# Attention of a two-layer model: two heads side by side in 64-row tiles, causal select on POOL, stores in stack order

## Chip, cores and metric

The kernel runs on one core of a Trainium2 chip. The metric is the device time of one execution in microseconds; the median of three runs is given. The profile is that of one more execution, taken by the hardware profiler.

## What is computed

The input x is [16, 256, 128] (16 sequences, 256 tokens, 128 channels; 4096 tokens in all). Four blocks follow, each as `x = x + block(layernorm(x))`: a gated linear recurrence, a matrix product, a second recurrence of the RWKV kind, and this last one, the part that matters here:

```python
def _attn(x, ln_w, ln_b, conv_w, attn_w, proj_w, n_head):   # n_head = 16, D = C // n_head = 8
    h = _layernorm(x, ln_w, ln_b)
    ...                                                      # depthwise causal convolution of 3 taps over the tokens
    qkv = h @ attn_w
    q, k, v = jnp.split(qkv, 3, axis=-1)
    ...
    q = q * cos + _rotate_half(q) * sin
    k = k * cos + _rotate_half(k) * sin
    scores = jnp.einsum('bqhd,bkhd->bhqk', q, k) / jnp.sqrt(jnp.float32(D))
    causal = jnp.tril(jnp.ones((T, T), dtype=bool))
    scores = jnp.where(causal, scores, jnp.float32(-1e+30))
    p = jax.nn.softmax(scores, axis=-1)
    y = jnp.einsum('bhqk,bkhd->bqhd', p, v).reshape(B, T, C)
    return y @ proj_w
```

After it a mixture of four experts is added, each token going to the expert with the largest router logit (hidden width 512, SiLU gate).

## The kernel before

Tokens are worked on in 8 chunks of 512 (two sequences). Stages A, B, C and D are the first three blocks and the projections for the attention; `dense` writes out their steps by hand, each chunk some steps behind the one before, in one fixed order for each engine. Stages F and G (the attention's output product, the router) and the 38 expert blocks come after the attention. Every engine has its own program, and semaphores order them; an engine does its instructions in the order in which they are written.

**Precision by parts.** q and k are fp32, and the bf16 matmuls of the scores get them as sums of three bf16 parts (high, middle, low). In stage D, TensorE makes the products, VectorE multiplies with the rope tables (`rotations`, L930), POOL adds the two halves (`rotate`, L496), ScalarE and VectorE split off the high and middle parts (`split`, L663 and L666; `remainder`, L940) and POOL makes the low part (`low_parts`, L504). They stand in the tile `kq`, which shares Y's memory, and SP stores them to DRAM in `store_parts` (L377): per chunk and operand one DMA with three parts. `kq` has two buffers, and the split of a chunk waits for the store of the chunk two before.

**Stacks.** `load_stack` (L392) reads them back for one sequence: six slots of 8 partitions, head and token along the free dimension, so that a matmul over 48 partitions adds the six products of parts (Q_PART, K_PART) at once. Q's stack has, at rows 96 and 97, minus the row maximum as high and low bf16 part, and K's stack has ones there. There are 12 DMAs a sequence and four lanes. `first_stacks` loads the first four sequences during stage D, in SP's order between the stores; `other_stacks` and `max_rows` (L416) do the rest.

**Attention.** `run_steps` goes through the sequences, with a hardware loop around groups of steps. In step s TensorE interleaves three sequences: the first scores of sequence s, the maxima of s-1, and the turned scores and weighted values of s-2; of s-3 the last outputs are transposed. A step has six groups g:
- `scores(2g)` and `scores(2g+1)` (L1165): queries on the partitions. Four batches of four heads for queries 0 to 127 (128 keys) and eight batches of two heads for queries 128 to 255 (256 keys), into PSUM banks 0 and 1. Each batch begins with a matmul of the identity and `masks_b` that puts -1e30 above the diagonal. VectorE takes each batch's maxima (`maximum`, L960).
- `turned_scores(g)` (L1186): keys on the partitions, K's stack as the weights, so that the maximum is subtracted within the matmul. Six groups: (key block 0, four heads) twice, (key block 1, eight heads), and the same again. Two banks a group, with a mask product in each. ScalarE takes Exp of both banks into `Pt` (L701), two buffers.
- `weigh(g-1)` (L1205): fp32 matmuls with the values `Vx`, 32 output columns a head, four heads in the four 32-column tiles of the array, into bank 6.
- `turn_maxima` in group 0, `turn_outputs` in groups 2 and 4. ScalarE copies bank 6 (`yr`, L709) and VectorE divides by the sums (`normalise`, L967, L971). `minus_max` (L981, L983) makes the two parts of the negative maxima.

POOL has one piece of work per sequence here: `spread_values` (L527) copies the values into `Vx`, two buffers, after `weigh` of the sequence two before is done.

Of the kernel before, what the change touches and what calls it, by code (L numbers as in the profile page):

```python
# [41 lines left out]
MAX_ROW = 96  # L42
# [5 lines left out]
GROUPS = ((0, 0, 4), (0, 4, 4), (1, 0, 8), (0, 8, 4), (0, 12, 4), (1, 8, 8))  # L48
NG = len(GROUPS)
NS = 12  # L50
# [76 lines left out]

def dense(parts):
# [19 lines left out]
def model_kernel(nc, x_in, params_in, w_in, w_out, w_ffn, disha2, w_kvr, w_o, w_qk, w_v, w_proj,  # L148
# [3 lines left out]
    qk_dram = nc.dram_tensor("qk_parts", [2, 3, P, TOK], BF16, kind="Internal").ap()  # L152
# [5 lines left out]
    with ExitStack() as ctx:  # L158
# [6 lines left out]
        def signal(name, per=1):  # L165
# [32 lines left out]
        masks = sb("masks", [P, 2, P])  # L198
        masks_b = sb("masks_b", [P, 2, 4, P], BF16)
# [21 lines left out]
        QS = stack_q[:].bitcast(BF16).rearrange("p (l h t) -> p l h t", l=LANES, h=H)  # L221
# [3 lines left out]
        KS = stack_k[:].bitcast(BF16).rearrange("p (l h t) -> p l h t", l=LANES, h=H)  # L225
        Vx = sb("Vx", [P, 2, 2, H, 32])
        Pt = mix[:].rearrange("p u n t -> p (u n t)")[:, 0:2048].rearrange("p (u n) -> p u n", u=2)
        M = sb("M", [P, 2, 2, H])

        mp = hp[:].rearrange("p u s t -> p (u s t)").bitcast(BF16)[0:H, 0:LANES * 2 * T].rearrange(  # L230
            "h (l r t) -> h l r t", l=LANES, r=2)
# [78 lines left out]
        s_st = Lanes([sem(f"s_st{u}") for u in range(2)], 32)  # L310
        s_ldst = Lanes([sem(f"s_ldst{u}") for u in range(LANES)], 16 * 12)
        s_mrow = Lanes([sem(f"s_mrow{u}") for u in range(LANES)], 32)
# [3 lines left out]
        s_mp = signal("s_mp", 2)  # L316
        s_ST = signal("s_ST", NG)
        s_exp = signal("s_exp", NG)
        s_pv = signal("s_pv", NG)
# [46 lines left out]
        def _(sp):  # L366
# [19 lines left out]
            def load_stack(b, u, turn):  # L386
# [25 lines left out]
            def max_rows(b, u, turn):  # L412

                sp.wait_ge(s_mp.sem, s_mp.done(b))
                for r in range(2):
                    sp.dma_start(QS[MAX_ROW + r:MAX_ROW + r + 1, u, :, :], mp[:, u, r, :])\  # L416
                      .then_inc(s_mrow.sems[u], 16)
# [5 lines left out]
            in_turn(sp, B, [(0, other_stacks), (2, max_rows)], LANES)  # L423
# [29 lines left out]
        def _(pool):  # L453
            for s in (s_rv, s_dif, s_vx, s_full, s_res, s_lo, s_yC):
                s.start(pool)
            fills = ((ones[:], 1.0), (hp[:], 0.0), (stack_q[:], 0.0), (stack_k[:], 0.0), (Vx[:], 0.0),
                     (KS[MAX_ROW:MAX_ROW + 2, :, :, :], 1.0), (Vx[:, :, :, :, D:D + 1], 1.0))

# [72 lines left out]

            pool.wait_ge(s_v.sem, s_v.done(NCH - 1))
            in_turn(pool, B, [(0, spread_values)])
# [39 lines left out]
        def _(act):  # L573
            for s in (s_xsC, s_tap, s_res2, s_xT, s_actA, s_sig, s_hi, s_v, s_exp, s_yr, s_xTG, s_lg, s_hT, s_silu, s_gTc):
# [13 lines left out]
            def constants(c, u, turn):  # L588

                copies = [(masks_b[:, :, k, :], masks[:]) for k in range(4)]  # L590
# [102 lines left out]

            def attend(s, at, live):
                if not live(2):
                    return
# [703 lines left out]
```

## Time and profile before

| | us |
|---|---|
| median of 3 runs | 772.43 (771.95 to 772.93) |
| profiled execution, span from first to last instruction | 769.9 |
| PE busy | 561.3 (73%) |
| DVE busy | 445.5 (58%) |
| ACT busy | 311.8 (40%) |
| POOL busy | 254.5 (33%) |

The profile names TensorE PE (its weight loads PEld), VectorE DVE, ScalarE ACT, GpSimd POOL and SyncE SP. It gives for each engine the busy time, for each of 40 slices of the span the busy tenths, and groups instructions by line. The chain of waits is followed back from the last instruction: at each step to what released it. Its durations are net: the time from one piece to the next, while a single matmul's own duration covers its way through the array too. The attention stage lies between about 290 and 537 us.

### The profile page before, as it was taken

The page shows a single profiled execution, that of the slowest core. Times are in us where ns is not written, and L with a number is a line of the kernel's source. Part 1 is how long each engine was busy: PE and PEld are TensorE (multiplying, and loading weights), DVE is VectorE, ACT ScalarE, POOL GpSimd, SP SyncE. Part 2 cuts the span into 40 slices and gives each one's busy share as a digit, 9 for nine tenths or more (in the row PEclk, how much of TensorE's full clock was granted, in tenths as well). Part 3 has the DMA queues.
Part 4 walks back from the last instruction along what each step waited for, and adds up shares of the span by engine and source line. Part 5 has one row for each costly group of instructions (what it writes and reads, how often), then busy time and mean ns, then how long its engine had stood idle before and what let it go on. Part 6 is the DMA issues. An engine that isn't in the chain of part 4 may idle for free.

```text
span 769.9 us, 12947 instructions
## 1 busy us (share of the span) xinstructions
PE 561.3 (73%) x3944; PEld 362.7 (47%) x3979; DVE 445.5 (58%) x1149; ACT 311.8 (40%) x495; POOL 254.5 (33%) x257
## 2 busy tenths in 40 slices
PE   0766125576567557999999999997746499969993
PEld 0433124243333223666666666664635256636562
DVE  5676888899687558667667667641854112212221
ACT  1655002643335431455555555564212134424441
POOL 1343950463247652000000000000227767742322
PEclk9898558788978778899999999999955799979998
DMA  7000600000014651143343443203102222221110
GB/s 193 0 0 1 255 5 1 0 1 1 0 42 91 130 170 61 19 64 48 60 62 47 58 63 46 42 3 114 52 17 63 66 83 82 65 62 47 57 45 7
DMA packets 55463, 42.79 MB, mean 56 GB/s; under 512 B 6384, under 2 KB 52851, under 8 KB 54657
## 3 DMA queue, kind: packets, MB, share of 16 engines
q1 hardware_dynamic: 49568, 34.39, 20.2%
q0 software_dynamic: 3264, 6.32, 2.3%
q10 hardware_dynamic: 2592, 1.61, 0.7%
q8 instruction: 19, 0.31, 0.2%
q14 instruction: 20, 0.16, 0.1%
HBM read 24.44 MB, written 17.99 MB: 55 GB/s over the span
## 4 chain that ended last, share of the span: by engine, by line
PE 43%; issue 17%; DVE 14%; POOL 13%; ACT 7%; SPq 2%; DMA 2%; DVEq 1%; POOLq 0%; ACTq 0%
PE ps L1311 8%; PE ps L1215 6%; PE ps L1201 5%; PE ps L1327 4%; ACT mix L701 3%; PE ps L1181 3%; POOL XR L514 3%; POOL sorted_in L537 3%; POOL sorted_res L537 2%; PE ps L1225 2%; DVE xs L819 2%; PE ps L1107 2%; PE ps L1178 2%; POOL rv L496 2%; SPq L392 2%
## 5 line engine op out<-in xcount | busy, mean ns | idle before, releaser
L960 DVE TENSOR_REDUCE M<-ps 128x2 f32<-128x512 f32 (+1 forms) x192 | 129.4, 686 | 49.0 <-PE ps L1173 25.2
L701 ACT ACTIVATE mix<-ps 128x1024 f32<-128x1024 f32 x96 | 97.5, 1024 | 81.9 <-PE ps L1201 81.5
L1063 DVE TENSOR_TENSOR gv<-tr,ps 128x512 f32<-128x512 f32 x38 | 26.1, 687 | 115.8 <-ACT tr L737 115.8
L1311 PE MATMUL ps<-stack_q,stack_k 128*128 x152 | 80.4, 654 | 10.4 <-ACT stack_k L731 10.3
L1094 PE MATMUL ps<-ident,xs 128*128 128x128 f32 x128 | 24.6, 326 | 81.8 <-DVE xs L819 76.6
L527 POOL COPY Vx<-V 128x128 f32 (+1 forms) x32 | 8.4, 294 | 210.7 <-PE ps L1215 210.7
L1201 PE MATMUL ps<-stack_q,stack_k 128*128 128x128 bf16 (+1 forms) x512 | 70.4, 246 | 1.2 <-issue 0.3
L1215 PE MATMUL ps<-mix,Vx 128*32 128x128 f32 (+1 forms) x1024 | 61.5, 335 | 7.4 <-ACT mix L701 6.7
L1142 PE MATMUL ps<-ga,W_qk 128*128 128x512 f32 x64 | 44.4, 856 | 26.2 <-DVE mix L930 22.1
L1094 PEld LDWEIGHTS ps<-ident,xs 128*128 128x128 f32 x128 | 17.3, 167 | 91.8 <-issue 90.7
L566 POOL DMA_INDIRECT out<-stack_k x38 | 37.5, 987 | 67.0 <-DVE stack_k L1072 61.9
L1181 PE MATMUL ps<-stack_k,stack_q 96*128 96x256 bf16 x256 | 50.5, 279 | 0.0
L1327 PEld LDWEIGHTS ps<-stack_q,ga 128*128 128x128 f32 x304 | 40.4, 194 | 20.2 <-issue 20.2
L1201 PEld LDWEIGHTS ps<-stack_q,stack_k 128*128 128x128 bf16 x512 | 44.7, 98 | 10.9
L737 ACT ACTIVATE tr<-ps 128x512 f32<-128x512 f32 x38 | 22.7, 597 | 64.3 <-PE ps L1311 64.3
L604 ACT COPY xT<-ps 128x512 f32<-128x512 f32 x24 | 14.0, 584 | 83.9 <-PE ps L1094 83.9
L1311 PEld LDWEIGHTS ps<-stack_q,stack_k 128*128 128x128 f32 x152 | 27.2, 199 | 40.1 <-issue 40.1
L537 POOL DMA_INDIRECT sorted_in<-Y,stack_k x32 | 31.2, 976 | 32.5 <-DVE stack_k L1052 23.2
L1327 PE MATMUL ps<-stack_q,ga 128*128 x304 | 40.6, 277 | 1.5 <-ACT ga L742 1.5
L1142 PEld LDWEIGHTS ps<-ga,W_qk 128*128 128x128 f32 x64 | 17.1, 281 | 48.1 <-DVE ga L921 27.6
L514 POOL TENSOR_SCALAR XR<-X,rp,mr 128x128 f32<-128x128 f32 x32 | 22.5, 710 | 48.0 <-ACT xs L640 33.7
L1178 PE MATMUL ps<-masks_b,ident_b 128*128 128x256 bf16 x128 | 35.9, 281 | 2.3 <-DVE M L960 1.8
(157 smaller groups left out, 1199.4 us busy)
## 6 DMA issues: line engine op xcount, KB each, us to landing
qk_parts<-Y SPq DMA_DIRECT2D x16, 384.0 KB, 3.0
stack_q<-qk_parts SPq DMA_DIRECT2D x96, 64.0 KB
stack_k<-qk_parts SPq DMA_DIRECT2D x96, 64.0 KB
sorted_res<-stack_q SPq DMA_DIRECT2D x2, 1225.5 KB, 9.2
stack_k<-sorted_res SPq DMA_DIRECT2D x38, 64.5 KB, 1.9
sorted_in<-stack_q SPq DMA_DIRECT2D x2, 1216.0 KB, 6.8
stack_k<-sorted_in SPq DMA_DIRECT2D x38, 64.0 KB, 2.1
X<-in_x SPq DMA_DIRECT2D x8, 256.0 KB, 7.6
```

Of the source, the lines that this page charges most:

```text
L514: ins = pool.tensor_scalar(XRES[:, n, :], X[:, n, :], f[:, n:n + 1], mr[:, n:n + 1], ALU.mult, ALU.add)
L537: pool.indirect_dma_start(out=to[g], out_offset=bass.IndirectOffsetOnAxis(ap=pos[:, t:t + 1], axis=0), in_=rows[:, t, :], in_offset=None). ...
L701: nc.scalar.activation(Pt[:, g % 2, :].rearrange("p (k n) -> p k n", k=2), ps[:, 2 + 2 * (g % 2):4 + 2 * (g % 2), :], ACT.Exp, scale=SCALE ...
L960: dve.tensor_reduce(to, src, AX_X, ALU.max).then_inc(s_max.sem, 1)
L1094: ins = pe.transpose(ps[:, 0, j * P:(j + 1) * P], src, ident[:])
L1142: pe.matmul(ps[:, 1 + n, :], W_qk[:, n * C:(n + 1) * C], hc[:, u, :], start=True, stop=True).then_inc(s_mmD.sem, 1)
L1178: pe.matmul(bank.rearrange("p (h k c) -> p h k c", h=2, k=2)[:, :, 1, :], ident_b[:], masks_b[:, 0, 0:2, :], start=True, stop=False, skip_ ...
L1181: ins = pe.matmul(bank[:, k * T:(k + 1) * T], QS[0:MAX_ROW, lane, h + k, P:T], KS[0:MAX_ROW, lane, h + k, :], start=False, stop=True, skip ...
L1201: ins = pe.matmul(bank[:, k * w:(k + 1) * w], KS[:, lane, h, kb * P:(kb + 1) * P], QS[:, lane, h, kb * P:T], start=False, stop=True, skip_ ...
L1215: ins = pe.matmul(ps[32 * j:32 * j + 32, 6, q * T + kb * P:(q + 1) * T], Vx[:, u, kb, h, :], Pt[:, g % 2, k * w:(k + 1) * w], start=(g % 3 ...
L1311: ins = pe.matmul(ps[:, 1 + 2 * n + u % 2, :], hT[:, u % 2, :], W_up[:, ds(e * 2 + n * FF, FF)], start=True, stop=True)
L1327: ins = pe.matmul(ps[:, 6 + u % 2, 0:C], gT[:, u % 2, f * P:(f + 1) * P], W_down[:, ds(e + f * C, C)], start=(f == 0), stop=(f == FB - 1))
```

## The change

The maximum's rows, the two score passes, the mask and the layout in DRAM are changed together:
- **Stacks**: heads 0 to 7 ("side 0") lie in partitions 0 to 63 and heads 8 to 15 ("side 1") in 64 to 127, each with 48 rows of slots, two rows for the maxima and the rest unused. The columns of W_qk and the rope tables are reordered on the host so that a side's 64 channels are ordered by dimension, then head; the rows of W_proj are reordered to match the order of the outputs.
- **Stores**: DRAM holds six slots instead of three parts, so some parts are stored more than once (a broadcast source); 10 DMAs a chunk. A load of one side's stack is one DMA of 48 partitions in runs of 8 heads x 256 tokens; 4 DMAs a sequence instead of 12. The max rows go in 4 DMAs instead of 2.
- **First scores**: 64 queries at a time, so the keys that are never seen are left out in steps of 64: batches (query block, first head, heads per side) in STEPS, 11 instead of 12. Each side has its own 64-row, 64-column tile.
- **Turned scores**: each side has its own 64-row tile of 128 columns and its own bank. No mask matmuls.
- **Mask**: after Exp, POOL sets the exponents above the diagonal to zero with `affine_select` (`cut_future`), on the first 128 queries of each head's block; `weigh` waits for that. `Pt` has three buffers, and `weigh(g)` runs two groups later rather than one; the last two of a sequence run in the next step.
- **Maxima**: VectorE's reduce gives them negated and `split_maxima` makes the two bf16 parts before TensorE transposes them (4 transposes instead of 2); ScalarE copies the result.
- `unrolled` takes the place of `run_steps` on all engines: no loops.

```diff
-GROUPS = ((0, 0, 4), (0, 4, 4), (1, 0, 8), (0, 8, 4), (0, 12, 4), (1, 8, 8))
+GROUPS = ((0, 0, 2), (0, 2, 2), (1, 0, 4), (0, 4, 2), (0, 6, 2), (1, 4, 4))
 NG = len(GROUPS)
-NS = 12
+NBUF = 3
+
+STEPS = ((3, 0, 2), (3, 2, 2), (3, 4, 2), (3, 6, 2), (2, 0, 2), (2, 2, 2), (2, 4, 2), (2, 6, 2),
+         (1, 0, 4), (1, 4, 4), (0, 0, 8))
...
+def unrolled(n, step, lag, period=2):
+    for s in range(n + lag):
+        step(s, lambda l: (s - l, (s - l) % period, (s - l) // period), lambda l: 0 <= s - l < n)
...
             def store_parts(c, u, turn):
-                for n in range(2):
-                    sp.wait_ge(s_lo.sem, s_lo.done(c, n + 1))
-                    sp.dma_start(qk_dram[n, :, :, ds(c * CH, CH)].rearrange("a p t -> p a t"),
-                                 kq[:, u, n, :, :]).then_inc(s_st.sems[u], 16)
+                seqs = slice(c * SPC, (c + 1) * SPC)
+                def store(n, first, count, part, parts):
+                    for s in range(SPC):
+                        src = kq[:, u, n, part:part + parts, s * T:(s + 1) * T]
+                        if parts < count:
+                            src = src.to_broadcast([P, count, T])
+                        sp.dma_start(qk_dram[n, c * SPC + s, first:first + count, :, :].rearrange("a p t -> p a t"),
+                                     src).then_inc(s_st.sems[u], 16)
...
+                sp.wait_ge(s_lo.sem, s_lo.done(c, 1))
+                store(0, 0, 3, 0, 1)
+                store(0, 3, 2, 1, 1)
+                store_both(0, 5, 2)
+                sp.wait_ge(s_lo.sem, s_lo.done(c, 2))
+                store(1, 0, 3, 0, 3)
+                store(1, 3, 2, 0, 2)
+                store_both(1, 5, 0)
...
-                for n, (dst, split) in enumerate(((QS, Q_PART), (KS, K_PART))):
-                    for k, part in enumerate(split):
+                for n, dst in enumerate((QS, KS)):
+                    for side in range(2):
                         sp.dma_start(
-                            dst[D * k:D * (k + 1), u, :, :],
-                            qk_dram[n, part, :, ds(b * T, T)].rearrange("(h d) t -> d h t", d=D),
+                            dst[SIDE * side:SIDE * side + ROWS, u, :, :],
+                            qk_dram[n, ds(b, 1), :, SIDE * side:SIDE * (side + 1), :].rearrange(
+                                "o a (d h) t -> (o a) d (h t)", d=D),
                         ).then_inc(s_ldst.sems[u], 16)
...
+            def cut_future(b, u, turn):
+                for g, (kb, h0, nh) in enumerate(GROUPS):
+                    pool.wait_ge(s_exp.sem, s_exp.done(b, g + 1))
+                    w = T - kb * P
+                    at = Pt[:, g % NBUF, :].rearrange("p (k t) -> p k t", t=w)[:, :, 0:P]
+                    pool.affine_select(out=at, in_=at, pattern=[[0, 2 * nh], [1, P]], compare_op=ALU.is_ge, fill=zero,
+                                       base=0, channel_multiplier=-1).then_inc(s_cut.sem, 1)
...
+            def attend(s, at, live):
+                if live(2):
+                    cut_future(*at(2))
+                if live(0):
+                    spread_values(*at(0))
...
             def scores(b, lane, n):
                 pe.wait_ge(s_max.sem, s_max.done(b, n - 1))
...
+                i, h0, nh = STEPS[n]
+                w = SIDE * (i + 1)
+                for side in range(2):
+                    r = slice(SIDE * side, SIDE * (side + 1))
+                    at = ps[r, (b * NS + n) % 2, 0:nh * w].rearrange("p (h k) -> p h k", h=nh)
+                    pe.matmul(at[:, :, w - SIDE:w], ident_b[r, r], masks_b[r, 0:nh, :], start=True, stop=False,
                               skip_group_check=True)
+                for k in range(nh):
+                    for side in range(2):
+                        r = slice(SIDE * side, SIDE * side + ROWS)
+                        ins = pe.matmul(ps[SIDE * side:SIDE * (side + 1), (b * NS + n) % 2, k * w:(k + 1) * w],
+                                        QS[r, lane, h0 + k, SIDE * i:SIDE * (i + 1)], KS[r, lane, h0 + k, 0:w],
+                                        start=False, stop=True, skip_group_check=True)
...
             def turned_scores(b, lane, g):
...
+                for k in range(nh):
+                    for side in range(2):
+                        r = slice(SIDE * side, SIDE * side + ROWS + 2)
+                        ins = pe.matmul(ps[:, 2 + 2 * (g % 2) + side, k * w:(k + 1) * w],
+                                        KS[r, lane, h0 + k, kb * P:(kb + 1) * P], QS[r, lane, h0 + k, kb * P:T],
+                                        start=(k == 0), stop=True, skip_group_check=True)
...
-                pe.wait_ge(s_exp.sem, s_exp.done(b, g + 1))
+                pe.wait_ge(s_cut.sem, s_cut.done(b, g + 1))
...
-                    if live(2) and g > 0:
-                        weigh(b2, lane2 % 2, g - 1)
-                    if g == 0 and live(1):
+                    if g < 2 and live(3):
+                        weigh(b3, lane3 % 2, g + 4)
+                    if g >= 2 and live(2):
+                        weigh(b2, lane2 % 2, g - 2)
+                    if g == 1 and live(1):
```

## Rows read from the trace of the kernel before

**Rows 1.** The page: TensorE's busy tenths in 40 slices of 19.2 us.

```profile
PE   0766125576567557999999999997746499969993
```

**Rows 2.** Windows of the attention: busy us of PE, PEld, DVE, ACT, POOL; granted clock; DMA.

```profile
291.40:308.70 17.30, 13.85 (x79) 6.24 (x80) 15.80 (x27) 0.62 (x1) 3.20 (x6) 0.82 0.14 46
...
322.80:481.60 158.80, 153.15 (x1762) 103.79 (x1782) 108.30 (x220) 86.18 (x94) 5.85 (x22) 1.00 0.40 56
...
509.90:537.00 27.10, 21.92 (x270) 13.38 (x272) 5.08 (x19) 16.03 (x19) 0.53 (x2) 1.00 0.16 54
```

**Rows 3.** Timeline of SP: the loads of two sequences, 11 steps apart (start, us).

```profile
322.82 2.42 SPq L392 DMA_DIRECT2D stack_q<-qk_parts  x6
...
481.64 2.32 SPq L392 DMA_DIRECT2D stack_q<-qk_parts  x6
```

**Rows 4.** Chain of waits within one step: start, us, what.

```profile
397.97 1.15 issue
...
401.57 0.22 PE ps L1201 x4
...
402.23 0.11 PE ps L1178
...
402.56 0.57 PE ps L1215 x8
403.13 0.59 PE ps L1225 x4
...
405.03 0.57 PE ps L1215 x16
```

**Rows 5.** Lines of POOL: instructions of L462 and L514 (ns min/median/max), L527.

```profile
L462 POOL MEMSET ones<- x1: 312/312/312, 1.3 to 1.3; 128x256 f32 x1
L462 POOL MEMSET hp<- x1: 962/962/962, 1.7 to 1.7; 128x1032 f32 x1
...
L514 POOL TENSOR_SCALAR XR<-X,rp,mr x32: 445/465/1570, 16.9 to 177.6; 128x128 f32<-128x128 f32 x32
...
L514 POOL TENSOR_SCALAR XR<-X,rsq,mr 128x128 f32<-128x128 f32 x16 | 15.7, 992 | 19.1 <-DVE xs L819 19.1
...
L527 POOL COPY Vx<-V 128x128 f32 x28 | 7.4, 295 | 210.7 <-PE ps L1215 210.7
```

**Rows 6.** Lines of ScalarE and VectorE, 322.8 to 481.6 us (busy, mean ns | idle before).

```profile
L701 ACT ACTIVATE mix<-ps 128x1024 f32<-128x1024 f32 x67 | 68.1, 1024 | 62.0 <-PE ps L1201 62.0
L960 DVE TENSOR_REDUCE M<-ps 128x2 f32<-128x512 f32 x88 | 60.0, 688 | 17.6 <-PE ps L1181 16.4
...
L709 ACT COPY xs<-ps 128x512 f32<-128x512 f32 x22 | 12.9, 586 | 8.4 <-PE ps L1215 8.4
...
L971 DVE TENSOR_TENSOR Y<-ps,rden 128x64 f32 x40 | 7.5, 223 | 3.2 <-DVE rden L967 1.6
...
L967 DVE RECIPROCAL rden<-ps 128x16 f32<-128x16 f32 x22 | 5.7, 257 | 10.2 <-PE ps L1225 10.2
```

**Rows 7.** Timeline of ScalarE at the end: two sequences' first Exp.

```profile
510.25 1.02 ACT L701 ACTIVATE mix<-ps 128x1024 f32<-128x1024 f32 x1 [1.67 <-PE ps L1201]
...
521.11 1.02 ACT L701 ACTIVATE mix<-ps 128x1024 f32<-128x1024 f32 x1 [1.36 <-PE ps L1201]
```

**Rows 8.** Stage D: a window of stores, one of stack loads (last two: DMA share, GB/s); a wait.

```profile
237.00:238.00 1.00, 1.00 (x2) 0.41 (x2) 0.00 (x0) 0.00 (x0) 1.00 (x2) 0.50 1.02 333
244.00:245.00 1.00, 1.00 (x4) 0.49 (x3) 1.00 (x2) 1.00 (x3) 1.00 (x2) 1.00 0.62 79
...
ACT Y L663 <- DMA qk_parts<-Y: 16.7, 2, 9.0
```

**Rows 9.** Chain of waits in stage D: POOL's products of chunks 0, 1 and 7.

```profile
219.37 2.50 POOL rv L496 x2
...
228.06 2.46 POOL rv L496 x2
...
287.58 2.50 POOL rv L496 x2
```

More of the change, by code:

```diff
@@ L41 @@
 K_PART = (0, 1, 2, 0, 1, 0)
-MAX_ROW = 96
+NSLOT = len(Q_PART)
+ROWS = NSLOT * D
+HP = H // 2
+SIDE = 64
 LANES = 4
@@ L588, in constants @@
             def constants(c, u, turn):
-                copies = [(masks_b[:, :, k, :], masks[:]) for k in range(4)]
+                copies = [(masks_b[:], masks[:].rearrange("p (o k) -> p o k", o=1).to_broadcast([P, HP, SIDE]))]
                 copies += [(before_b[:], before[:]), (ones_b[:], ones[:, 0:P]), (XR[:, :, C], codes[:])]
@@ L692, in _, with exponents @@
                    ("D", 0, keep("D"))])
+            def exponents(b, g):
+                act.wait_ge(s_ST.sem, s_ST.done(b, g + 1))
+                if g >= NBUF:
+                    act.wait_ge(s_pv.sem, s_pv.done(b, g + 1 - NBUF))
+                else:
+                    act.wait_ge(s_pv.sem, s_pv.done(b - 1, g + 1 - NBUF + NG))
+                nc.scalar.activation(Pt[:, g % NBUF, :].rearrange("p (k n) -> p k n", k=2),
+                                     ps[:, 2 + 2 * (g % 2):4 + 2 * (g % 2), :], ACT.Exp,
+                                     scale=SCALE).then_inc(s_exp.sem, 1)
@@ new lines, in take_outputs, with take_maxima @@
+            def take_outputs(b, half):
+                act.wait_ge(s_pv.sem, s_pv.done(b, 3 * half + 3))
+                act.wait_ge(s_yT.sem, s_yT.done(b, half - 1))
+                nc.scalar.copy(yr[:, half, :], ps[:, 6, :]).then_inc(s_yr.sem, 1)
+            def take_maxima(b, u, turn):
+                act.wait_ge(s_mT.sem, s_mT.done(b))
+                s_mrow.wait_freed(act, u, turn)
+                nc.scalar.copy(mp[:, u, :, :], ps[0:2 * HP, 7, 0:4 * P // 2].bitcast(BF16).rearrange(
+                    "r (i t) -> r i t", i=4)).then_inc(s_mp.sem, 1)
@@ L1228, in turn_maxima @@
             def turn_maxima(b, u):
-                pe.wait_ge(s_max.sem, s_max.done(b))
-                for q in range(2):
-                    ins = pe.transpose(ps[0:H, 7, q * P:(q + 1) * P], M[:, u, q, :], ident[:])
+                pe.wait_ge(s_mh.sem, s_mh.done(b))
+                for i in range(4):
+                    ins = pe.transpose(ps[0:2 * HP, 7, i * P // 2:(i + 1) * P // 2].bitcast(BF16),
+                                       Mh[:, u, i, :, :].rearrange("p r h -> p (r h)"), ident_b[:])
                 ins.then_inc(s_mT.sem, 1)
@@ L1362 @@
     wq, wk, wv = (g[F + "attn_w"][:, k * C:(k + 1) * C] for k in range(3))
+    spread = np.arange(C).reshape(2, HP, D).transpose(0, 2, 1).reshape(-1)
+    taken = np.concatenate([np.arange(D) + D * (HP * side + 4 * half + (j - 2 * side) % 4)
+                            for half in range(2) for side in range(2) for j in range(4)])
     columns = [g["L0_attn_w_norm"], g["L0_attn_lambda_log"], g[L1 + "time_mix_k"], g[L1 + "time_mix_v"],
@@ L1371 @@
     sign = np.where(np.arange(D) < D // 2, -1.0, 1.0)[:, None]
-    rope = np.stack([np.tile(np.cos(angle), (H, 1)), np.tile(np.sin(angle) * sign, (H, 1))], 1).astype(np.float32)
+    rope = np.stack([np.tile(np.cos(angle), (H, 1))[spread], np.tile(np.sin(angle) * sign, (H, 1))[spread]],
+                    1).astype(np.float32)
     q, k = np.arange(P)[:, None], np.arange(P)[None, :]
     before = (q < k).astype(np.float32)
-    mask = np.stack([np.where(k > q, -1e30, 0.0), np.where(q > k, -1e30, 0.0)], 1).astype(np.float32)
+    mask = np.where(k[:, :SIDE] > q % SIDE, -1e30, 0.0).astype(np.float32)
     arrays = {
```

188 lines of the change are left out of this document (87 added, 101 removed).

## The prediction

> **What bounds the kernel now.** I read TensorE's strip of slices first. From about 290 to 537 us it shows almost only nines [rows 1], and this is the attention stage that the diff rewrites. The windows then split the stage [rows 2]: a start of 17.3 us in which VectorE is busy for 15.8 (only the first scores and their maxima run), a middle in which TensorE is busy 153.15 of 158.8 us at a granted clock of 1.00 (2.4 GHz), and an end of 27.1 us. The middle goes in steps, one for each of the 16 sequences. SP's loads show the rhythm: those that begin at 322.82 and at 481.64 us are 11 steps apart, so a step takes 158.82 / 11 = 14.44 us [rows 3]. The same stretch by line has ScalarE at 86 and VectorE at 108 of 158.8 us, POOL at 6 [rows 2]. So TensorE sets the step, and its program order sets who waits.
>
> **What a step of TensorE is made of.** The chain of waits gives net prices [rows 4]: 256 bf16 columns 0.11 us, so 512 columns 0.22, four matmuls of 128 columns with a weight load each 0.22, a group of `weigh` 0.57, four fp32 transposes 0.59. First scores: 4 x (0.22 + 0.22) + 8 x (0.11 + 0.22) = 4.40. Turned scores: 4 groups x 2 x 0.33 + 2 groups x 2 x 0.44 = 4.40. `weigh` 6 x 0.57 = 3.42, output transposes 2 x 0.59 = 1.18, maxima 0.21. Sum 13.61; 0.83 are handoffs, among them the table load with its 1.15 us gap once in two steps [rows 4].
>
> **First scores.** There are 11 batches in place of 12. A batch is two mask products and nh products for each side, the sides in tiles (rows 0-63, outputs 0-63) and (rows 64-127, outputs 64-127). If both sides stream together, the cost is the columns of one side, at 0.055 us for 128: four batches at 128 + 512 columns 0.275 each, four at 128 + 384 0.22, two at 256 + 512 0.33, one at 512 + 512 0.44; together 3.08, a gain of 1.32. If they stream one after the other it is 6.16, a loss of 1.76.
>
> **Turned scores.** The masks go, and a group is nh pairs, side by side in 64-row tiles that write two banks: 512 columns, 0.22, times 6 = 1.32, a gain of 3.08. One after the other: 2.64. No row shows two row tiles at work together. The nearest one is `weigh`: its four heads sit in four 32-column tiles, and 8 fp32 matmuls of 256 columns take 0.57 us, exactly as long as 16 of 128 [rows 4]. A transpose streams 128 fp32 columns in about 0.15 (0.59 / 4), so 8 of 256 columns one after the other would take some 2.4 us. The array does run tiles side by side, so I take both gains.
>
> **What the small pieces and the tiles cost.** (a) The last batches have 16 products of 64 columns, and two turned groups have 8 of 128; four load-and-multiply pairs of 128 in 0.22 say that a pair costs at most 0.055 [rows 4]. If the 86 + 32 loads of a step cost that each and overlapped nothing, 6.5 us would stand in place of 4.40, +2.1; at nothing, 0. Near the lower end, as loads hide behind products in every row of now: 0.44 for the two turned groups and 0.3 for the scores. (b) The array changes its tile form more often: about 24 + 3 times a step in place of about 15. No row prices a change alone. Around a `weigh` group, which is two changes, all above its columns is within 0.57, so a change is between 0 and 0.2; at 0.07, 12 more cost 0.85. The Trainium skill, "TensorEngine Tiling (Array Packing)", section Tiling Modes, says that a change of tiling mode drains the engine; it puts no number on that, no run here isolates it, and the sum goes by the bounds above.
>
> **The causal select on POOL.** This is new, and stands between Exp and `weigh`: 4 selects of 512 and 2 of 1024 elements a step. POOL's fills take 0.312 us for 256 elements and 0.962 for 1032, so 0.84 ns each and 0.1 fixed. The copy of 128 takes 0.295 (1.54 ns each after the fixed part), the two-operation scale 0.465 for 128 (2.9) and, next to VectorE's work, up to 0.99 on average (7) [rows 5]. Select has one input, so I take the copy: 0.89 and 1.67 us, 6.9 a step. Bounds 4.0 (fill) and 12.4 (scale, undisturbed). At 6.9 POOL isn't the bound, but its order matters: `spread_values` of the sequence two ahead stands behind the six selects of a step and waits for the last `weigh` of the older sequence, which TensorE now runs in slot 1 of the next step. Behind that wait are the copies (0.59) and select 0, and TensorE wants select 0 for its first `weigh` in slot 2. Between the two it has only two batches, one turned group and the maxima, about 1.1 us, against 0.59 + 0.89 + 0.3 of handoffs = 1.8. So a stall of 0.7 a step. POOL's own loop is 6.9 + 0.59 + one `weigh` 0.6 + 0.3 = 8.4.
>
> **VectorE and ScalarE.** Maxima: 7 of 512 columns at 0.686, 4 of 384 at about 0.55 (between 0.51, in proportion, and 0.686) = 7.0; the two normalisations 2 x (0.257 + 2 x 0.22) = 1.4 [rows 6]; the hi/lo split is two small operations in a row, 0.6 with handoffs, for the 0.82 of `minus_max`. Floor 9.3 with waits. ScalarE: 6 x 1.024 + 2 x 0.586 + the maxima's copy 0.6 = 7.9 [rows 6]; unrolling removes the table load once in two steps. Both hide under TensorE as long as its step is over 9.5.
>
> **The step.** 3.08 + 1.32 + 3.42 + 1.18 + 0.22 = 9.22, + 0.74 (a) + 0.85 (b) + 0.7 (select) = 11.5. Of now's 0.83 unnamed handoffs the table load goes and little is left: 11.6, a gain of 2.84 a step. 14 steps run the full program (those that begin at about 308.7 to 495.5).
>
> **Start and end.** The start is VectorE's: 2 x 8.65 = 17.3 now, and 2 x (7.0 + 0.75) = 15.5 after: -1.8. The end is now 27.1 us for two steps without first scores and a remainder; Exp begins at 510.25 and 521.11, 10.86 apart [rows 7]. There a step is a chain of exp and `weigh`, and only two groups of slack are new: with 1.02 x 6 + 2 x 0.59 + 0.2 x 6 = 8.5, and 3 behind it, 20.5: -6.6. Attention in all: 245.6 - 1.8 - 6.6 - 14 x 2.84 = 197.4, so -48.2.
>
> **Stores and loads.** A chunk now stores six slots instead of three parts, 1.57 MB instead of 0.79, in 10 issues. Stores of now stream at 333 GB/s [rows 8], so 4.7 us a chunk; at the same time for each packet, which are now half as long, 9.4. The stage's beat is 8.65 us (POOL's product at 219.37, 228.06) [rows 9]. The 48 loads of the first four sequences, each into 8 partitions, go at 80 GB/s and hold back SP's queue, where the stores wait behind them: ScalarE waits 16.7 us for a store [rows 8]. Now 16 loads into 48 partitions in runs of 4 KB do it, 3.1 MB in all. No row has their like; between the stores' rate and that of now they take 9.4 to 39 us of the queues, and as six times as many partitions are open to each, I take them near the first. What is to be won is small: by the beat, POOL's last product would start at 219.37 + 7 x 8.65 = 279.9 rather than 287.58 [rows 9], 7.7 us. The other bound: the last split waits for the store of chunk 5. From about 227.4, six stores at 9.4 and the loads at half the stores' rate, 18.8, end at 302.6, where now that split follows POOL's product at 290.1: +12.5. I take -4, as the stores fit the beat at 4.7 and overrun it only at the bound. Loads of later sequences are the same bytes in a shorter step, 786 KB in 11.6 us: 68 GB/s, under even the 80 of now, and the max rows queue behind them with half a step to spare. POOL's fills of the K stack get shorter, in a stage in which no part of the chain is POOL's: nothing.
>
> **Sum.** Span 769.9 - 48.2 - 4 = 717.7; the median of the runs is 2.5 above the profiled span, so **720.2**.
>
> **Rivals.** (A) The scores' two sides don't stream together, because both write one bank, each its half of the partitions. Then a step has 3.08 more, 14.7, and the time is 720.2 + 43 = 763. For it: no row shows it; against: `weigh`'s four tiles write one bank at once. The Trainium skill, the same page, section "Gotcha 1: PSUM Pressure", says that different row tiles can't access one PSUM bank simultaneously; by it the scores would be serial, and no row here has row tiles. Chance 0.10. (B) No row tiles stream together at all, so the change doesn't do what it says: 6.16 + 2.64 + 3.42 + 1.40 + 0.85 + 0.7 = 15.2 a step, +0.8 against now, 11 more in 14 steps, about what start, end and stores give: 770. Chance 0.04. (C) Slower: the select becomes the bound. POOL's loop is C + 1.5, C the six selects. The result crosses the old time where a step is about 14.7, so C = 13.2, 3.1 ns an element. The undisturbed scale is at 2.9, the disturbed one beyond it [rows 5]; at 3.6 (0.465 over 128) C is 15.3, the step 16.8, the two end steps 6.8 longer: 720.2 + 73 + 14 = 807. For it: Exp's tiles are read with a three-level pattern and an index comparison. Against: one input, no scalars from memory, and VectorE's maxima read PSUM. Chance 0.09. (D) Tile changes and small loads cost nothing and the select is quick: VectorE bounds at 9.8: 720.2 - 25 = 695. Chance 0.07. (E) The clock: with TensorE at 80% busy in the start window it was granted 0.82 [rows 2]; if the shorter step leaves gaps, 5% of 10 us a step is 7 us in all. This is inside the forecast's own range, 705 to 740, chance 0.70.
>
> **Chances and range.** A gain or loss of 0.2% (1.5 us) is about what a measurement of this kernel can tell from no change. Faster: 0.70 + 0.10 + 0.07 = 0.87; same 0.04; slower 0.09. The range goes from D to A, 694 to 765.
>
> **What would show it.** In the trace after: steps 11.6 apart; a scores batch of 256-wide pairs at 0.28 us in the chain and not 0.55 (A); a turned group at 0.22 to 0.45 and not 0.44 with 0.8 for the other (B); the select at 0.9 and 1.7 us, with `spread_values` waiting for `weigh` and the first `weigh` of a sequence waiting for the select by some 0.7; VectorE near 80% busy in the middle; fewer than 5 us of waits for the stores. Wrong if POOL or VectorE is the engine without gaps, if the clock falls below 0.95 in the middle, or if TensorE waits for the stacks.

## The result, and the profile after

The changed kernel takes 709.51 us (706.96 to 712.61, four runs) beside 772.68 for the kernel before on the same chip: a ratio of 0.9163, 95% interval 0.9123 to 0.9204. The forecast was 720.2. The profiled execution has a span of 708.8 us, 61.1 less than before.

TensorE's strip, and windows of the stage (window, busy us of PE, PEld, DVE, ACT, POOL, granted clock, DMA share, GB/s): start, third step, middle, end.

```profile
PE   0767344675646647999999999967565799699993
```

```profile
275.46:291.90 16.44, 14.13 (x168) 8.21 (x170) 13.07 (x24) 2.48 (x3) 3.20 (x6) 0.50 0.49 135
291.90:306.25 14.35, 14.31 (x159) 6.58 (x159) 7.89 (x14) 6.16 (x7) 3.63 (x5) 0.50 0.01 2
306.25:430.74 124.49, 123.83 (x2138) 67.26 (x2142) 90.93 (x210) 85.30 (x99) 56.64 (x88) 1.00 0.22 73
453.00:475.00 22.00, 17.04 (x263) 8.44 (x262) 4.75 (x21) 15.65 (x20) 11.12 (x16) 1.00 0.24 82
```

In the middle TensorE is idle for 0.66 of 124.49 us; before it was for 5.65 of 158.80 [rows 2]. The rhythm, by SP's loads, 11 steps apart: 124.49 / 11 = 11.32 us a step where it was 14.44 [rows 3].

```profile
306.25 1.51 SPq L429 DMA_DIRECT2D stack_q<-qk_parts  x2
...
430.74 1.50 SPq L429 DMA_DIRECT2D stack_q<-qk_parts  x2
```

One step in the chain of waits (start, us, what), which answers to [rows 4]. L1251 is the mask product, L1256 the first scores, L1269 the turned scores, L1284 `weigh`, L586 the select, L575 `spread_values`.

```profile
366.38 0.17 PE ps L1251 x2
366.55 0.22 PE ps L1256 x4
366.77 0.63 PE ps L1284 x14
367.40 0.05 issue
367.46 0.53 POOL Vx L575 x2
367.98 0.59 POOL mix L586
368.58 0.04 issue
368.62 0.64 PE ps L1284 x8
369.26 0.17 PE ps L1251 x2
369.44 0.17 PE ps L1256 x4
369.60 0.32 PE ps L1269 x4
...
370.27 0.57 PE ps L1284 x8
370.83 0.59 PE ps L1295 x4
371.43 0.23 PE ps L1251 x2
371.65 0.23 PE ps L1256 x8
...
373.23 0.33 PE ps L1251 x2
373.56 0.25 PE ps L1256 x16
373.81 0.33 PE ps L1269 x8
```

"L1256 x4" at 0.22 is two heads on each side, 256 columns each. By the price of before (256 columns 0.11 us) the 4 x 256 columns one after the other would take 0.44, so the two sides stream at once, though they write one PSUM bank. The starts of the single products leave no other reading, such as products that run one after the other in half the time. Of the four, these two have begun before 366.50, within 0.01 us of each other, and the other two begin at 366.50 and 366.51:

```profile
366.39 0.28 PE L1256 MATMUL ps<-stack_k,stack_q 48*64 48x256 bf16 x2
```

The lines of POOL in the same stretch have the operation that no row of before showed (busy, mean ns | idle before):

```profile
L586 POOL TENSOR_SCALAR_AFFINE_SELECT mix<-mix 128x512 f32<-128x512 f32 x44 | 27.4, 634 | 24.8 <-ACT mix L765 24.8
L586 POOL TENSOR_SCALAR_AFFINE_SELECT mix<-mix 128x1024 f32<-128x1024 f32 x22 | 24.0, 1092 | 18.0 <-ACT mix L765 18.0
```

**Where the 61.1 us are.** The first stage-F transpose moves from 535.93 to 474.89 us, and what is behind it takes as long as before (234.0 and 233.9). Ahead of it: the first maxima come 15.9 earlier (291.36 to 275.46); the start of the attention is 0.9 shorter (17.3 to 16.4), the 14 full steps 39.7 (201.2 to 14.4 + 13 x 11.32), the end 4.5 (26.0 to 21.5).

The 15.9 was the surprise, because 14.3 of it is there before stage D begins: POOL's product of chunk 0 starts at 205.03 where it started at 219.37 [rows 9]. The place is stage B. Timelines of POOL's fills and of VectorE there, first before, then after (start, us, engine, line; two fences a kernel, POOL's and VectorE's):

```profile
84.04 6.95 POOL L462 MEMSET stack_k<- 128x8192 f32 x1
...
92.94 13.75 POOL L462 MEMSET stack_k<- 2x16384 bf16 x1
```

```profile
80.66 10.47 DVE L819 TENSOR_SCALAR xs<-X,mean,rsq 128x128 f32<-128x128 f32 x4
...
96.25 10.46 DVE L784 TENSOR_SCALAR mean<-mean 128x16 f32<-128x16 f32 x1
```

```profile
82.36 1.84 POOL L510 MEMSET Vx<- 128x2048 f32 x1
84.25 7.10 POOL L510 MEMSET stack_k<- 32x4096 uint32 x2
```

```profile
78.99 5.36 DVE L901 TENSOR_SCALAR xs<-X,mean,rsq 128x128 f32<-128x128 f32 x4
...
89.46 1.93 DVE L866 TENSOR_SCALAR mean<-mean 128x16 f32<-128x16 f32 x1
```

A scaling of 16 columns that takes 0.17 us elsewhere lasts 10.46, until 106.71, and POOL's fill ends at 106.69. After the change the same instruction ends at 91.39, the fill at 91.35. VectorE was held until the fill was over. The change had replaced the fp32 fill of K's whole stack (6.95 us) and the bf16 fill of two rows (13.75) by two short 32-bit ones (7.10 together), and had put the fill of `Vx` (1.84) ahead of them. So both held places are shorter: the group of four scalings lasts 5.36 for 10.47 and the small one 1.93 for 10.46, 13.6 us in all. Another 1.7 us of lead stood there before the first of them (78.99 for 80.66), and about 1 us is lost again by stage D. That lead isn't the change's as far as the runs show: e1, with the program of before up to there, begins the group at 79.16, and e2, with the program of after, at 75.42. Positions in two traces of one program differ by such amounts.

### The profile page after: what moved, and what is told of

The parts are those of the page before. It is cut to its first block, busy times and chain, and to the rows that moved or that the text cites. A ratio compares the mean times of both kernels' runs of the same rounds, so it can differ in the third digit from the quotient of the medians.

```text
span 708.8 us, 13207 instructions
## 1 busy us (share of the span) xinstructions
PE 519.7 (73%) x4490; PEld 313.2 (44%) x4491; DVE 408.8 (58%) x1133; ACT 310.7 (44%) x502; POOL 315.5 (45%) x353
## 4 chain that ended last, share of the span: by engine, by line
PE 43%; issue 16%; POOL 15%; DVE 13%; SPq 5%; ACT 4%; DMA 2%; DVEq 2%; POOLq 0%; ACTq 0%
PE ps L1384 9%; PE ps L1284 8%; PE ps L1256 5%; PE ps L1251 4%; PE ps L1400 4%; PE ps L1269 4%; POOL sorted_in L601 3%; POOL sorted_res L601 3%; SPq L401 3%; PE ps L1295 3%; PE ps L1185 2%; POOL XR L562 2%; ACT stack_k L813 2%; DVE mix L975 2%; DVE xs L901 2%
## 5 line engine op out<-in xcount | busy, mean ns | idle before, releaser
L1039 DVE TENSOR_REDUCE M<-ps 128x2 f32<-128x512 f32 (+3 forms) x176 | 110.8, 640 | 39.8 <-PE ps L1256 36.1
L586 POOL TENSOR_SCALAR_AFFINE_SELECT mix<-mix 128x512 f32<-128x512 f32 (+1 forms) x96 | 74.9, 787 | 79.5 <-ACT mix L765 79.5
L1384 PE MATMUL ps<-stack_q,stack_k 128*128 x152 | 80.6, 655 | 10.4 <-ACT stack_k L813 10.2
L1256 PE MATMUL ps<-stack_k,stack_q 48*64 48x64 bf16 (+3 forms) x1024 | 71.3, 248 | 0.0
L1284 PE MATMUL ps<-mix,Vx 128*32 128x128 f32 (+1 forms) x1024 | 62.9, 341 | 4.1 <-ACT xs L773 2.4
L1220 PE MATMUL ps<-ga,W_qk 128*128 128x512 f32 x64 | 40.2, 787 | 28.9 <-DVE mix L1012 24.8
L1251 PE MATMUL ps<-masks_b,ident_b 64*64 64x128 bf16 (+2 forms) x352 | 50.1, 281 | 5.6 <-DVE M L1039 4.3
L1256 PEld LDWEIGHTS ps<-stack_k,stack_q 48*64 48x64 bf16 x1024 | 42.6, 117 | 2.3 <-issue 0.7
L1251 PEld LDWEIGHTS ps<-masks_b,ident_b 64*64 64x64 bf16 x352 | 19.5, 107 | 46.9 <-DVE M L1039 22.4
L1269 PE MATMUL ps<-stack_q,stack_k 50*128 50x128 bf16 (+1 forms) x512 | 39.0, 253 | 0.0
```

Source lines behind the costliest of these rows:

```text
L586: pool.affine_select(out=at, in_=at, pattern=[[0, 2 * nh], [1, P]], compare_op=ALU.is_ge, fill=zero, base=0, channel_multiplier=-1).then_i ...
L1039: dve.tensor_reduce(M[:, u, i, h:h + nh], ps[:, (b * NS + n) % 2, 0:nh * w].rearrange("p (h k) -> p h k", h=nh), AX_X, ALU.max, negate=Tru ...
L1220: pe.matmul(ps[:, 1 + n, :], W_qk[:, n * C:(n + 1) * C], hc[:, u, :], start=True, stop=True).then_inc(s_mmD.sem, 1)
L1251: pe.matmul(at[:, :, w - SIDE:w], ident_b[r, r], masks_b[r, 0:nh, :], start=True, stop=False, skip_group_check=True)
L1256: ins = pe.matmul(ps[SIDE * side:SIDE * (side + 1), (b * NS + n) % 2, k * w:(k + 1) * w], QS[r, lane, h0 + k, SIDE * i:SIDE * (i + 1)], KS ...
L1269: ins = pe.matmul(ps[:, 2 + 2 * (g % 2) + side, k * w:(k + 1) * w], KS[r, lane, h0 + k, kb * P:(kb + 1) * P], QS[r, lane, h0 + k, kb * P:T ...
```

## The experiments

Times are medians; where the kernel before had another median on that chip, the ratio to it is the fair number. e1 to e4 ran together (before 777.05, widely spread), e5 to e8 (before 773.03), and e9 and e10 (before 772.54). Beside the changed kernel's ratio of 0.9163 (0.9123 to 0.9204), the interval of e8 alone lies apart; for the other variants of the changed kernel the medians settle nothing, and what is read from them is read from places in the traces.

### e1: the kernel before with short fills

```
-            fills = (..., (stack_k[:], 0.0), (Vx[:], 0.0),
-                     (KS[MAX_ROW:MAX_ROW + 2, :, :, :], 1.0), ...)
+            fills = (..., (stack_k[:].bitcast(U32), 0x3F803F80), (Vx[:], 0.0), ...)
```

> The kernel before with one edit: K's stack is filled in one 32-bit memset of ones over all partitions (about 7 us on POOL), in place of a memset of zeros (6.95 us) and a bf16 memset of two partitions (13.75 us). Theory F: in stage B a VectorE instruction stands still while POOL fills (one of 10.46 us ended at 106.71 with the fill that ended at 106.69), so the fills lie on the chain; taking 13.75 us of fill away gives 12 to 14 us: about 759. Rival: the 14 us that the changed kernel was ahead when stage D began are the clock's or the constants'; then this kernel stays at 772.5 within 0.2%.

Measured: 762.66 us, ratio 0.9899 (0.9732 to 1.0066); span 760.1, 9.8 less than before's profiled one. POOL's first product in stage D is at 208.51 in place of 219.37. VectorE's scaling in e1:

```profile
94.75 0.17 DVE L784 TENSOR_SCALAR mean<-mean 128x16 f32<-128x16 f32 x1
```

The interval of the time takes in 1, so the positions in the trace carry this: one fill less, with nothing of the attention touched, gives 10.9 us at stage D. The scaling itself is 10.3 shorter. The group of four scalings still takes 10.48, since the fill of the whole stack stays where it was.

### e2: the changed kernel with the long fill put back

```
+                     (stack_k[SIDE + 32:SIDE + 34, :].bitcast(BF16), 1.0),
```

> The changed kernel with one more fill, the bf16 memset of two partitions that the kernel before had (13.75 us; the bytes are those that stand there anyway), so that POOL fills as long as before. Theory F: 709.5 + 13 = about 722 to 724, and stage D begins near 219 us as in the kernel before. Rival: 709.5, stage D begins near 205.

Measured: 721.90 us, ratio 0.9367 (0.9095 to 0.9638); span 719.0, 10.2 more; first product of stage D at 214.96 (+9.9), and the step is still 11.32. The held instruction is another one here, and it is longer:

```profile
88.07 13.55 DVE L872 TENSOR_SCALAR tv<-var 128x16 f32<-128x16 f32 x1
```

That is 13.4 us of waiting; the trace shows 9.9 at stage D because it was 3.6 ahead when the scalings began (75.42 for 78.99). With e1 it is shown from both sides that a fill put in or taken out moves stage D by what it holds VectorE. That the shorter first hold (5.1 us) belongs to the change as well is read from the two traces; no run isolates it.

### e3: no select on POOL

The causal select of the exponents is left out, so the outputs lack the causal mask; `weigh` waits for Exp.

```
-                if live(2):
-                    cut_future(*at(2))
...
-                pe.wait_ge(s_cut.sem, s_cut.done(b, g + 1))
+                pe.wait_ge(s_exp.sem, s_exp.done(b, g + 1))
```

> The changed kernel without the causal select: POOL only copies the values, and the weighting matmuls wait for the exponents alone. The output is then attention without the causal mask. Theory S (from the trace of the changed kernel): TensorE waits only some 0.28 us a step for a select, behind the wait of the copy for the last weighting of the older sequence, so 13 steps give 4 us, the end steps another 2: about 703 to 706. Rival (the prediction's price, 0.7 us a step): 10 to 12 us less, 698 to 700.

Measured: 705.08 us, ratio 0.9163 (0.9018 to 0.9308); span 702.9. A step is (426.94 - 303.96) / 11 = 11.18, 0.13 less than with the select. Of the 5.9 us of span, 1.6 are there before the first maxima (273.88 for 275.46) and 1.3 behind the first stage-F transpose (470.25 for 474.89), where the two programs are the same. The attention between them takes 196.4 for 199.4, so the select costs 3.1 us in all. In the full step only the first select of a sequence stands in the chain (367.98 above); the others are hidden.

### e4: the two sides one after the other in the program

```
-                for k in range(nh):
-                    for side in range(2):
+                for side in range(2):
+                    for k in range(nh):
```

in both kinds of scores.

> The changed kernel with the two inner loops exchanged in both score passes: all heads of side 0 first, then all of side 1, the same instructions in another order. Theory T: two sides run at once only where neighbouring matmuls are on different row tiles, so now they run one after the other, except where the order passes from one side to the other. First scores then cost up to 1.45 us more for the 256-wide ones... in sum at most 3.1 a step for the first and 1.3 for the turned scores, less what overlaps at the change of sides: 3 to 4.4 us a step, 709.5 + 14 x 3.7 = about 750 to 770. Rival: the array keeps tiles apart whatever the order (the order of instructions doesn't matter), 709.5; or nothing runs at once even now, also 709.5.

Measured: 715.87 us, ratio 0.9277 (0.9064 to 0.9490); step 11.54. I had expected the sides to stop overlapping, and they didn't. The chain:

```profile
364.17 0.40 PE ps L1256 x16
...
366.24 0.22 PE ps L1256 x4
```

Two heads a side take 0.22 in either order, and here too two of the four products begin together, at 366.07 and 366.08; only the run of eight small ones on one side loses, 0.40 for 0.25. So this run doesn't measure what "no overlap" costs; it shows that for two products a side the overlap needs no strict alternation.

### e5: the two batches of first scores next to each other

Each group's order is scores, scores, turned, `weigh` in place of scores, turned, scores, `weigh`.

> The changed kernel with the two batches of first scores of a group one after the other, then the turned group, then the weighting: three changes of the array's tile form in a group in place of four. Theory C (from the changed kernel's chain: the first matmuls behind a change take 0.17 us for 128 columns and 0.32 for 512, where the columns are 0.055 and 0.22, so a change costs about 0.1 us): 5 changes fewer, 0.5 to 0.6 us a step, 11.31 becomes 10.8, in 14 steps 7 us: about 702. Rival: the second batch now comes too early for VectorE's reduce of the batch before, and TensorE waits there as long as it saves: step 11.3, 709.5.

Measured: 705.25 us, ratio 0.9119 (0.9052 to 0.9185); step (427.09 - 304.69) / 11 = 11.13, 0.19 less. The chain prices the change of tile form:

```profile
363.28 0.17 PE ps L1251 x2
363.46 0.22 PE ps L1256 x4
363.68 0.06 PE ps L1251 x2
363.74 0.22 PE ps L1256 x4
...
370.61 0.28 issue
370.90 0.59 ACT xs L773
```

The same mask product takes 0.17 behind another form and 0.06 behind its own: a change costs 0.11 us. Five changes fewer a step should bring 0.55; 0.19 came, and the last two lines say where some of the rest is: `weigh` now waits for ScalarE's copy of the outputs, which stood under the second batch before. From the first maxima to the first stage-F transpose the gain is 3.6 us (195.8 for 199.4); the rest of the shorter span (702.5 for 708.8) lies almost all behind the attention, where nothing was changed.

### e6: the fills at the start of the kernel

```
-            fill(0)
-            fill(1)
+            for n in range(len(fills)):
+                fill(n)
```

> The changed kernel with all of POOL's fills (some 17 us) at its very start, where it idles until about 17 us, and the clearing of the sorted buffers after them. Theory F (POOL's fills hold VectorE's scaling instructions): in stage B of the changed kernel four of those take 5.4 us instead of 1.1 and one takes 1.9 instead of 0.2, so about 6 us go: 703. It may cost up to 3 us at the start, where POOL's first work waits for its fills. Rival: no gain, as these waits were beside others: 709.5.

Measured: 712.67 us, ratio 0.9219 (0.9151 to 0.9286). No gain shows: stage B is free of the stall, but VectorE is now held at the start, and the first product of stage D is at 205.77 for 205.03.

```profile
12.04 7.00 DVE L870 TENSOR_SCALAR tv<-var 128x16 f32<-128x16 f32 x1
```

A fill costs what it holds, wherever VectorE has such work due.

### e7: the stack loads later in SP's order

```
-            dense([("D", 3, store_parts), ("D", 4, first_stacks)])
+            dense([("D", 3, store_parts), ("D", 8, first_stacks)])
```

> The changed kernel with the stack loads of the first four sequences four chunks later in SP's order, behind the stores of chunks 4 and 5. Theory Q: in stage D the chain runs through SP's queue, full of 8 loads that each take 0.69 us to issue, twice, until ScalarE gets its buffer (waits of 15.2 us); with the loads behind, the beat of 8.65 us holds and POOL's last product starts at 205.0 + 60.5 = 265.5 instead of 271.7: 6 us, about 703. Rival: doubled stores alone fill the DMA queues, the wait stays, and the first stacks come late as well: 709 to 715.

Measured: 714.34 us, ratio 0.9246 (0.9163 to 0.9330). Half of the expectation held: without loads between the stores the last product of stage D is at 260.30, where it was at 271.68, and the first maxima at 267.65 for 275.46. The trace was 1.3 ahead when stage D began (203.69), so the loads cost about 10 us of that stage. But then TensorE's third step, which holds the first turned scores, can't begin, ScalarE's first Exp waits until 296.68, and the load that was at 306.25 is at 309.61. The wait isn't for a stack. It is for the rows of the maxima (`stack_q<-hp`), which SP issues only when the last stores have landed:

```profile
287.56 3.42 DMA qk_parts<-Y
...
291.04 0.77 SPq L456
```

```profile
PE ps L1251 <- DMA stack_q<-hp: 11.3, 1, 11.3
```

The last stores, now behind and between the moved loads, land at 291.01, and with them the maxima's rows go from 287.40 to 291.04. The loads would have to move without pushing the last stores back; that was not tried.

### e8: filler products in the first two steps

A bf16 product of the identity and the masks over the whole array, into a bank in no use, behind each batch of the first two steps, to see whether a fuller TensorE brings the clock back.

> The changed kernel with one idle full-array bf16 matmul of 512 columns (0.22 us at the full clock, into an unused bank) behind each batch of first scores in the first two steps, where TensorE waits for VectorE. Theory K: in the changed kernel the granted clock was 0.50 from 276 to 306 us although TensorE was busy 80 to 100%, while the kernel before had 1.00 in most of its first two steps with full-array work of the same busy share; with full-array work between, the clock rises in these steps and the third step runs at 1.00: 3 us of it and 1 of the first two, about 705.5. Rival: the clock falls because of the 2 us without any matmul before the stage, and stays whatever fills the steps: 709.5 to 712.

Measured: 718.24 us, ratio 0.9296 (0.9223 to 0.9369). TensorE was busy for 28.58 of 30 us, and the clock stayed at its lower level. The filler products only cost time: the first maxima come 1.4 earlier than in the changed kernel (274.03), the load that was at 306.25 is at 313.12, and the ratio lies clear above the changed kernel's 0.9163.

```profile
276.00:306.00 30.00, 28.58 (x238) 12.60 (x240) 16.60 (x29) 5.38 (x6) 3.22 (x8) 0.50 0.21 59
```

### e9: the kernel before without the attention's loop

The steps are written out, as in the changed kernel.

> The kernel before with the attention's steps written out one after another instead of a loop over two. Its steady steps left TensorE idle 5.65 of 158.80 us, 0.51 us a step, and the chain there has 1.15 us of issue once in two steps; after the change the same loop leaves 0.66 of 124.49. Theory: these idle stretches are the loop's turn-round and are 0.5 of the 3.1 us a step that the change gave back, so without the loop the old step is 13.9 and the span 6 to 7 us shorter, near 766. Rival: they are waits on the exponents, that only end where the issue gap stood; then the step stays 14.4 and the time 771 to 774.

Measured: 770.61 us, ratio 0.9968 (0.9932 to 1.0004); the loads at 342.19 and 484.25 are ten steps apart, 14.21 a step. The profiled execution is the longest of the ten (776.78), but the granted clock in these steps is 1.00, as before. Neither expectation: 0.23 us a step were the loop's, and TensorE is still idle for 3.25 of 142.06 us, 0.33 a step where it was 0.51.

### e10: both small improvements together

The order of e5, and

```
-            fills = (..., (stack_q[:], 0.0), (Vx[:], 0.0),
-                     (KS_words[32:SIDE, :].bitcast(U32), PAIR_OF_ONES),
-                     (KS_words[SIDE + 32:P, :].bitcast(U32), PAIR_OF_ONES), ...)
+            fills = (..., (QS_words, 0.0), (Vx[:], 0.0), (KS_words.bitcast(U32), PAIR_OF_ONES), ...)
```

> The changed kernel with two small things at once: the two first-score batches of a step side by side in the order (worth 0.19 us a step, some 4 us of span, when alone), and the two stacks filled by one memset each over the 4096 words that are used (two of 3.5 us, in place of 6.9 + 3.5 + 3.5). Theory, from the fills: VectorE's two-port work is held for as long as the memsets last, so 6.9 us fewer of them start the attention 5 to 7 us earlier, and span and time come to 697 to 699 and 698 to 701. Rival: two of the three fills were hidden beside work that waits anyway (with the fills moved to the start nothing was gained), then only the order counts: 704 to 706.

Measured: 707.18 us (701.02 to 708.83, six runs), ratio 0.9163 (0.9113 to 0.9214). The profiled execution is one of 701.08 us with a span of 699.2, 9.6 less than the changed kernel's: first product of stage D at 202.1 (-2.9, where 5 to 7 were expected at the start of the attention), the load at 301.51 (-4.7), step 11.13. The attention takes 195.8 for 199.4, and 2.6 of the 9.6 lie behind it, where nothing was changed. The other runs at 706 us and more have a mean granted clock of 0.845 to 0.848 where the two at 701 have 0.858 and 0.859. So the trace has some 7 us in the places that were edited, and the medians can't tell this kernel from the changed one.

## Why the prediction was right, and where it wasn't

**The sides stream together (rival A, B).** Right, and A fell: 4 x 256 columns into one bank take 0.22 us, half of what one after the other would. The Trainium skill, "TensorEngine Tiling (Array Packing)", section "Gotcha 1: PSUM Pressure", has different row tiles not able to access one bank at once. Here the two row tiles are also two column tiles, each with its own half of the partitions, and the measurement decides against the rule for that case.

**The step: 11.32 for 11.6, by terms that were off in both directions.** That the sum came so near is in part luck. The columns were right (9.2). Small pieces (a) were put at 0.74; they are near nothing: 16 products of 64 columns, eight a side, take 0.25 where their columns alone give 0.22, and a turned group of eight takes 0.33 where one of four takes 0.32. Tile changes (b) were put at 0.85; each costs 0.11 (e5), and the 17 ahead of the score batches and the turned groups make 1.87. The Trainium skill, the same page, section Tiling Modes, has a change of mode drain the engine; this trace agrees, with 0.11 us. The stall at select 0 was put at 0.7; e3 finds 0.13. Together 9.2 + 0.03 + 1.87 + 0.13 = 11.2, and 0.1 remains unnamed. A batch of 256-wide pairs takes 0.39 with its mask product, where 0.28 was the sign of streaming together and 0.55 of rival A. The failed step in (b) is the reading that, as all above `weigh`'s columns is within 0.57, a value of 0.07 in the middle would do. The trace of before had the price, though the prediction says that no row has it alone: the mask product of 256 columns takes 0.11 behind the turned scores (402.23 in [rows 4]) and 0.21 behind `weigh`.

```profile
405.61 0.21 PE ps L1178
...
406.69 0.11 PE ps L1178
```

It stands there four times a step, so 0.4 of the 0.83 that were put down to handoffs were changes already.

**The select (rival C).** 0.634 and 1.092 us, 0.9 ns an element: 4 x 0.634 + 2 x 1.092 = 4.7 a step where 6.9 was taken and 4.0 was the lower bound. It is nearer to the fill than to the copy. POOL is at 57 of 124 us in the middle and isn't the bound.

**Start and end.** The start takes 16.4 for the forecast's 15.5, and the end is 4.5 shorter where 6.6 were forecast: each gives less than hoped. The third step isn't in the sum at all: it takes 14.4 us, like an old one, because the granted clock is 0.50 until 306 us, where a chain piece such as the pair batch takes 0.43. That is 3 us on 14 steps, and (E) had it as 5% of ten us a step in the middle, which stayed at 1.00. Attention in all: -45.1 for -48.2.

**Stores and loads.** Predicted -4 in stage D, found -1.6. The waits for stores fell only from 16.7 to 15.2 [rows 8], where fewer than 5 was to be the sign:

```profile
ACT Y L728 <- DMA qk_parts<-Y: 15.2, 2, 9.1
```

The chain there runs through SP's queue:

```profile
232.01 0.69 SPq L429
233.78 1.22 SPq L401
235.04 2.30 SPq L401
```

The issues of the 16 loads, two times eight at about 0.7 us, stand between the stores and take SP 6 us each time. Behind them the ten stores of a chunk take SP 9.1 us (232.75 to 241.81), where in e7 they take 5.3 (219.91 to 225.16). e7 without the loads keeps the beat until then. The failed step is that I weighed bytes against the queues' rate and did not count SP's issues, which are on the path by themselves. How much of the slower stores is the loads' bytes, no run separates.

**The fills.** "Nothing", since no part of the chain in that stage was POOL's. This is the step that failed: the shorter fills gave 13.6 us of VectorE's time in stage B, and the lead of 14.3 at stage D made the forecast 10.7 us too slow (14.3 less 2.4 in stage D and 3.1 in the attention leaves 8.8; the median is 0.7 above the profiled span where 2.5 was taken, which gives the rest). The range of 694 to 765 was wide enough to hold the miss. The chain of waits names the engine that is late, and it named VectorE, with instructions of 10.46 us; only their length, 60 times that of their like, told that something else held them. The Trainium skill, "SBUF — State Buffer", section "Who interferes with whom", says that GpSimd shares a port pair with VectorE, that a `tensor_scalar` in a two-port mode takes it, and that the one that comes second waits for the whole of the other's instruction. The trace agrees: 106.71 and 106.69. Laid beside the removed 13.75 us fill, that rule would have given most of the 14.3.

**Open.** Why the clock is at 0.50 from 276 to 306 us. Before it was 0.82 in the start [rows 2], but 0.70 over the same start in e1 and e9, which have that attention too. All the variants of the changed kernel have 0.50 to 0.57 over their start of two steps; e5 and e10 have 0.54 for the first 30 us because the rise falls into them. In each trace it rises late in the third step or within 3 us behind it, and that step is the first in which TensorE hardly pauses: here it is busy for 11.96 of the 12 us from 292 to 304, and the clock rises between 306 and 307. In the start it is busy for 14.13 of 16.44 us, in pieces between waits for VectorE. e8 brought that share to 95% and not the clock, so a fuller TensorE alone didn't do it; whether the pauses that were left, the form of the tiles or what went before (stage D, with TensorE 40 to 70% busy in the strip) keeps it down wasn't separated.

## What to carry to other kernels

Look, in the chain of waits and in the groups, for instructions that last many times as long as their like, and lay the other engines' long instructions beside them: a change that shortens the one gains what the other lost. Price a new tile form by its changes as well as by its columns (the old trace may already have a change beside none of the same product), and put batches of one form side by side. Count the issues of a DMA queue that is on the path, not only its bytes, and before moving some of them look at what else waits in that queue. Before a few us are put down to an edit, compare the places ahead of it and behind it, where the programs are the same.

## What the runs showed of the hardware

- A fill on POOL holds VectorE's scaling operations until it ends: 10.46, 1.93, 13.55 (e2) and 7.00 us (e6) for instructions of 0.17. Batch statistics beside the same fills weren't held.
- A fill goes by its elements a partition, not by its partitions: 2 x 16384 bf16 13.75 us, 128 x 8192 words 6.92, 128 x 4096 words 3.51 (e10), 32 x 4096 words 3.52. Filled as 32-bit words, bf16 ones take half.
- Two 64-row, 64-column tiles stream at once into the two halves of one PSUM bank: 0.22 us for 2 x 2 x 256 columns in either program order, with products that begin within 0.01 us of each other.
- A change of tile form costs 0.11 us (0.17 for 0.06 after the change, 0.21 for 0.11 before it).
- The select is 0.634 us for 512 fp32 elements a partition and 1.092 for 1024.
- The granted clock stayed at 0.50, the lower of its two levels, for 30 us of a TensorE 86 to 99% busy, where the kernel before was granted 0.82, and 0.70 in e1 and e9, in its start.
